# Writing out the groups of attention as straight code in a kernel of expert layers and causal attention

### What does this kernel compute?

```python
x = x + 0.5 * ffn(layernorm(x), gate_w, gate_b, expert_w, expert_b)
x = x + attn(layernorm(x), Wq_down, Wk_down, Wv_down, ...)
x = x + 0.5 * ffn(layernorm(x), gate_w, gate_b, expert_w, expert_b)

# ffn: 8 experts, each weighted by how often a top-2 gate chose it
gate = einsum('bsd,ed->bse', x, gate_w) + gate_b
counts = histogram of top_k(gate, 2) over all tokens
out = einsum('bseh,e->bsh', relu(einsum('bsd,ehd->bseh', x, expert_w) + expert_b), counts) / total

# attn: 16 heads of size 8, q and k with a rotated half
scores = where(causal, einsum('bhqd,bhkd->bhqk', q, k) / sqrt(8), -inf)
y = einsum('bhqk,bhkd->bhqd', softmax(scores), v)
return y.transpose(0, 2, 1, 3).reshape(b, t, c) @ Wc
```

### What was edited?

The loops over groups 1 to 12 go away on all five engines. Their groups are written out with constants in the place of registers, and run straight on into groups 13 to 15. The work of a group, its order and its waits are the same. All engines have the same edit; that of SyncE, VectorE and GpSimd, then that of TensorE and ScalarE:

```diff
-LOOPS = 4
...
             group(0, 0, first=True)
-            with sp.Fori(0, LOOPS) as it:
-                for r in (1, 2, 3):
-                    group(N_RING * it + r, r % N_RING)
-            for n in range(N_RING * LOOPS + 1, N_GROUP):
+            for n in range(1, N_GROUP):
                 group(n, n % N_RING)
...
             group(0, 0, 0, first=True)
-            with pe.Fori(0, LOOPS) as it:
-                for r in (1, 2, 3):
-                    group(N_RING * it + r, r % N_RING, it + r // N_RING)
-            for n in range(N_RING * LOOPS + 1, N_GROUP):
+            for n in range(1, N_GROUP):
                 group(n, n % N_RING, n // N_RING)
```

More of the change, by code:

```diff
@@ L606, in _ @@
             group(0, 0, first=True)
-            with pool.Fori(0, LOOPS) as it:
-                for r in (1, 2, 3):
-                    group(N_RING * it + r, r % N_RING)
-            for n in range(N_RING * LOOPS + 1, N_GROUP):
+            for n in range(1, N_GROUP):
                 group(n, n % N_RING)
@@ L697, in _ @@
             group(0, 0, 0, first=True)
-            with act.Fori(0, LOOPS) as it:
-                for r in (1, 2, 3):
-                    group(N_RING * it + r, r % N_RING, it + r // N_RING)
-            for n in range(N_RING * LOOPS + 1, N_GROUP):
+            for n in range(1, N_GROUP):
                 group(n, n % N_RING, n // N_RING)
```

### What does the profiler show before the change?

How to read it: one execution, slowest core, us unless ns; L and a number is a source line. 1 busy time by engine, 2 the same in 40 slices (tenths; PEclk the granted TensorE clock), 3 DMA queues, 4 the chain that set the end, 5 groups by cost and what they waited for, 6 DMA issues and landing times.

```text
span 762.3 us, 15535 instructions
## 1 busy us (share of the span) xinstructions
PE 668.4 (88%) x4660; PEld 314.1 (41%) x4660; DVE 608.3 (80%) x1261; ACT 374.2 (49%) x725; POOL 151.9 (20%) x218
## 2 busy tenths in 40 slices
PE   2998887968999999799987999699999998776997
PEld 2964434533343333243332443234343323573443
DVE  6568888989898978598985998688798954556887
ACT  2510002551277757477765777477677786420000
POOL 4070112651021111122110222021222121300000
PEclk9999998995599989899996999899999999855999
DMA  8000000353101101101011011101011023110011
GB/s 282 5 0 0 1 0 0 130 174 110 36 10 52 39 16 51 44 13 51 33 25 48 19 37 51 34 21 48 19 39 51 5 63 117 29 41 0 1 55 55
DMA packets 34082, 34.41 MB, mean 45 GB/s; under 512 B 9952, under 2 KB 24544, under 8 KB 34016
## 3 DMA queue, kind: packets, MB, share of 16 engines
q1 hardware_dynamic: 34016, 33.50, 14.6%
HBM read 22.11 MB, written 10.75 MB: 43 GB/s over the span
## 4 chain that ended last, share of the span: by engine, by line
PE 58%; DVE 13%; SPq 11%; issue 7%; DMA 6%; ACT 3%; POOL 1%; DVEq 1%; ACTq 0%; POOLq 0%
PE bank L1136 14%; PE bank L1033 13%; PE bank L1117 11%; SPq L398 8%; PE bank L1104 8%; DVE pmax L900 5%; DMA den<-y_sb 4%; PE bank L990 3%; ACT prob L691 3%; SPq L418 2%; PE bank L982 2%; PE bank L1100 2%; DVE stats L723 2%; PE bank L1043 1%; DVE prob L849 1%
## 5 line engine op out<-in xcount | busy, mean ns | idle before, releaser
L900 DVE TENSOR_REDUCE pmax<-bank 128x1 f32<-128x512 f32 (+2 forms) x576 | 359.7, 681 | 56.1 <-PE bank L1104 53.1
L691 ACT ACTIVATE prob<-bank 128x512 f32<-128x512 f32 x576 | 310.3, 605 | 160.1 <-PE bank L1117 157.6
L1104 PE MATMUL bank<-stack_k,stack_q 48*128 48x128 bf16 (+2 forms) x1280 | 211.9, 280 | 8.9 <-DVE pmax L900 6.6
L1117 PE MATMUL bank<-stack_q,stack_k 50*128 50x512 bf16 (+3 forms) x768 | 192.3, 340 | 28.1 <-issue 16.1
L1136 PE MATMUL bank<-prob,v_st 128*32 128x512 f32 (+3 forms) x1536 | 170.4, 517 | 0.5 <-POOL prob L597 0.5
L597 POOL TENSOR_SCALAR_AFFINE_SELECT prob<-prob 128x512 f32<-128x512 f32 x128 | 79.4, 638 | 395.2 <-ACT prob L691 395.2
L1104 PEld LDWEIGHTS bank<-stack_k,stack_q 48*128 48x128 bf16 x1280 | 91.8, 99 | 86.6 <-DVE pmax L900 52.4
L1033 PE MATMUL bank<-xnt_all,ews 128*128 128x512 f32 x256 | 118.3, 620 | 8.0 <-DVE acc_odd L813 4.5
L1117 PEld LDWEIGHTS bank<-stack_q,stack_k 50*128 50x128 bf16 x768 | 57.0, 95 | 165.5 <-ACT prob L691 131.2
L1033 PEld LDWEIGHTS bank<-xnt_all,ews 128*128 128x128 f32 x256 | 50.0, 199 | 70.5 <-issue 57.5
L626 ACT COPY xnt<-bank 128x512 f32<-128x512 f32 x24 | 14.0, 585 | 96.0 <-PE bank L982 95.9
(11 more groups left out here) (92 smaller groups left out, 400.2 us busy)
## 6 DMA issues: line engine op xcount, KB each, us to landing
parts_dram<-parts SPq DMA_DIRECT2D x16, 384.0 KB, 3.5
stack_q<-parts_dram SPq DMA_DIRECT2D x32, 96.0 KB
stack_k<-parts_dram SPq DMA_DIRECT2D x32, 96.0 KB
x_sb<-x SPq DMA_DIRECT2D x4, 512.0 KB, 6.3
stack_q<-parts_dram SPq DMA_DIRECT2D x32, 64.0 KB
stack_k<-parts_dram SPq DMA_DIRECT2D x32, 64.0 KB
y_dram<-y_sb SPq DMA_DIRECT2D x64, 32.0 KB
y_sb<-y_dram SPq DMA_DIRECT2D x8, 256.0 KB, 2.9
```

Source lines behind the costliest of these rows:

```text
L691: nc.scalar.activation(prob[:, s % N_PBUF, :], st_ps[s % N_RING][:], ACT.Exp, scale=SCALE).then_inc(exp_done, 1)
L900: ins = nc.vector.tensor_reduce(pmax[:, j, qt:pieces[-1][0] + 1:step, c:c + 1], work[w][:].rearrange("p (a t) -> p a t", t=tiles * P), AX. ...
L1104: ins = nc.tensor.matmul(work[w][:, col:col + tiles * P], stack_q[r][rows, j // 2, qt * P:(qt + 1) * P], stack_k[r][rows, j // 2, k0 * P:( ...
L1117: ins = nc.tensor.matmul(st_ps[s % N_RING][:, col:col + w], stack_k[r][rows, j // 2, kt * P:(kt + 1) * P], stack_q[r][rows, j // 2, q:q + ...
```

### How long did it take before?

| | before |
|---|---|
| median of three runs | 766.2 us |
| the profiled execution, its own time | 765.14 us |
| its span in the trace | 762.3 us |
| instructions in the span | 15,535 |
| TensorE busy (matmuls) | 668.4 us, 88% |
| VectorE busy | 608.3 us, 80% |
| ScalarE busy | 374.2 us, 49% |
| GpSimd busy | 151.9 us, 20% |
| mean granted TensorE clock | 0.915 |

### What was expected?

The prediction took TensorE to bound the attention groups, with idle edges between trips on the path. From 766.2 us it took 16.1 us of idle time and 2 us of slow clock: 748.1 us, range 740 to 759 us.

### What happened to the run time?

The kernel now needs 3.7% less time.

| | before | after |
|---|---|---|
| median | 762.6 us (758.1 to 768.2, 4 runs) | 734.3 us (733.4 to 735.2, 4 runs) |
| ratio to the kernel before, 95% interval | | 0.963 (0.955 to 0.971) |
| span in the trace | 762.3 us | 733.5 us |
| instructions in the span | 15,535 | 13,127 |
| TensorE busy | 668.4 us | 657.9 us |

What follows compares the result with a forecast made beforehand.

Steps and rivals of the forecast that it cites:

- The idle time at the edges: Three edges between four loop trips: PE idle on "issue" with no other engine working, 16.1 us in all, on the path.
- Straight code feeding PE at full rate: Straight groups after the loop, 580 to 602 us: PE busy 21.26 of 22.00 us at clock 1.00.
- the term for the clock: Lower granted clock after each edge's gap: 0.5 to 1 us more for each edge, about 2 us.
- fewer register operations are worth nothing visible: Register operations that the change removes from the loop: no visible gain, no time in the sum.
- as the clock falls without an edge too, not all of it returns: Clock 0.91 from 252 to 280 us without an edge, so not all time lost to lower clock comes back.
- the groups as bound by TensorE: Attention groups, second trip of 80.7 us: TensorE busy 77.34, VectorE 71.44, ScalarE 60.40 us; the change leaves this work.
- The way to end slower: Code fetch lags during stack loads; PE stops some 5.4 us in each of twelve groups: 815 us; slower by over 2%: 0.05.

### Why was the prediction right in its direction and wrong in its size?

The forecast was 748 us in a range of 740 to 759; measured were 734.3 us, 13.7 us under it. Of these, 3.6 us are the time of before, which was forecast from 766.2 us and came out at 762.6. The other 10.1 us are the change itself: it gave 28.3 us in the place of 18.2.

**The main cause.** TensorE's branch back to the top of the loop is the largest part. With the loop on TensorE alone, all other engines straight, the kernel took 757.5 us against 734.3 with straight code everywhere, so it costs 23.2 us. It does so in two ways. At each of the three edges between four trips TensorE waits for code, 16.1 us in all in the kernel before and 16.6 us with TensorE's loop alone. And each stop is followed by a stretch at half clock in which PE works slowly, which makes the other 7 us.

**The idle time at the edges was right.** The prediction took 16.1 us of idle PE as lying on the path, and the wait is gone. Straight code feeding PE at full rate was right too: after the change PE has no wait on "issue" in the groups.

**The step that failed first is the term for the clock.** It was put at about 2 us, 0.5 to 1 us for each edge, from one batch of eight matmuls that took 1.93 us in place of 1.06. That counts one batch, not the length of the stretch. Three stretches of the kernel before, one behind each edge (start:end, us, busy us of PE, PEld, DVE, ACT and POOL, granted clock, DMA share, GB/s):

```profile
317.40:323.00 5.60, 5.60 (x27) 1.62 (x26) 3.13 (x6) 3.32 (x7) 0.64 (x1) 0.54 0.24 78
403.90:416.00 12.10, 12.06 (x68) 4.33 (x71) 7.58 (x15) 7.27 (x15) 0.64 (x1) 0.55 0.19 53
492.30:498.00 5.70, 5.52 (x28) 1.66 (x28) 3.39 (x6) 3.73 (x8) 0.64 (x1) 0.62 0.22 73
```

They make 5.2, 10.9 and 4.3 us at half clock with PE at work, 20.4 us. What that costs was measured in three kernels, and it is 6 to 8 us for three stops, not 2. With the loop on TensorE alone the kernel was 23.2 us slower than straight code, for 16.6 us of idle time: 6.6 us more than the idle time. Straight code in which TensorE was stopped three times for 5.6 us by a fill on GpSimd took 758.9 us, 24.6 more for 16.9 us of idle time: 7.7 us. With stops of 3.0 us it was 749.4 us, 15.1 more for 8.9 us: 6.2 us. The two kernels stopped by GpSimd have neither a branch nor late code at their stops, so it is the idle time that brings the slow work.

**The second step that failed is "fewer register operations are worth nothing visible", and with it the inference that, as the clock falls without an edge too, not all of it returns.** That it falls without an edge was right, but in the profiled pair this part returned as well. With the loop on SyncE alone the kernel took 743.3 us, 9.0 more than straight code and 7.5 more than with the loop on ScalarE, VectorE and GpSimd, though SyncE computes nothing. With its addresses from registers, SyncE's twelve stack loads of a group take 10.38 us in the place of 8.73, and the denominators are issued behind them. VectorE reads those between the maxima and waits for them; PE waits for the maxima. The kernel before shows this in a place that the prediction used as evidence of a fall of its own accord, the stretch from 252 to 280 us with a clock of 0.91:

```profile
270.93 0.35 DVE L946 RECIPROCAL rec<-den 128x32 f32<-128x32 f32 x1 [1.49 <-DMA den<-y_sb]
```

```profile
271.89 0.39 PE L1104 MATMUL bank<-stack_k,stack_q 48*128 48x512 bf16 x1 [1.06 <-DVE pmax L900]
```

```profile
274.00:282.00 8.00, 8.00 (x66) 3.19 (x63) 5.76 (x12) 4.10 (x8) 1.22 (x2) 0.57 0.01 3
```

VectorE waits 1.49 us for the denominators, PE 1.06 us for VectorE, and from 274.7 us PE works at half clock for 6.9 us. After the change the wait at this place is 0.38 us, and the clock stays at 1.00:

```profile
269.55 0.35 DVE L936 RECIPROCAL rec<-den 128x32 f32<-128x32 f32 x1 [0.38 <-DMA den<-y_sb]
```

The prediction took the groups as bound by TensorE from the busy times of the engines, in which a wait for SyncE can't appear. The page of before shows it in the chain of work that ended last: there the stack loads (L398) have 8% of the span and the denominators 4%.

```profile
PE bank L1136 14%; PE bank L1033 13%; PE bank L1117 11%; SPq L398 8%; PE bank L1104 8%; DVE pmax L900 5%; DMA den<-y_sb 4%; PE bank L990 3%; ACT prob L691 3%; SPq L418 2%; PE bank L982 2%; PE bank L1100 2%; DVE stats L723 2%; PE bank L1043 1%; DVE prob L849 1%
```

After the change the two have 1% each.

**The sum again, for the profiled pair.** Of the 32.2 us that the twelve groups gave, 16.1 are idle time at the edges, 4.0 other idle time of PE, and 12.1 PE's shorter busy time for the same instructions. These 12.1 us go with 30.7 us at half clock: 20.4 behind the edges, 6.9 and 3.4 behind two waits for denominators. That is 0.39 us for each, so by this estimate the edges' part is 8 us and that of the two waits 4 us. The price is not a constant: it was 0.26 us behind the three stops made by GpSimd, and 0.48 us in one group of a kernel whose loop has a single trip. The medians give the parts as 23.2 us for TensorE's loop, and 6 to 9 us for SyncE's: 9.0 us when it is the only loop, 7.5 us against the loops of the three others, and 6.0 us between TensorE straight alone (741.8 us) and TensorE and SyncE straight (735.8 us). Together that is 29 to 32 us, a little over the 28.3 us measured.

**The way to end slower did not come.** It was that straight code would be fetched too late in each group. TensorE's code came in 36 packets of 16 KB over the whole run, ten fewer than before, and PE never waited for one in the groups.

**What stays open.** Behind the groups the kernel after is 3.1 us longer in the profiled pair, with a mean clock of 0.87 against 0.89 there; no run looked into it. Why some waits for denominators are followed by half clock and others aren't isn't settled. In the groups of the eleven traces there are 22 waits of PE of 0.40 to 1.39 us for VectorE's maxima behind such a wait. Ten are followed by half clock within 3 us, among them one of 0.40 us in a kernel with constants for all of SyncE's addresses, and twelve are not, among them one of 1.18 us in the kernel with two trips. No stretch at half clock in the groups lacks either an edge, a stop or such a wait ahead of it; but no run took one wait away by itself. Nor was the part of SyncE's issue time that is registers, beside that of its branches, measured by itself.

### What carries over to other kernels?

Look at each engine's own branch instruction before costing a loop: here TensorE's in attention lasted 3.5 us and was followed by a second wait of 3 us, while those of its shorter loops lasted 0.24 us at most and the other engines' some 50 ns. When a stop of TensorE is removed, count the stretch at half clock behind it as well, by its length in the granted clock and not by one instruction; here each stop of 5.5 us cost about 8. And an engine that only issues transfers can hold the fastest one: follow what is queued behind its slow issues to the first instruction that waits for it in order.

### What did the runs show of the hardware that was not expected?

A loop that ran on SyncE alone made the kernel 9.0 us slower (743.3 against 734.3 us), with waits of VectorE for the denominators of up to 1.8 us.

Waits of PE of about one microsecond and less were followed within 3 us by a stretch at half clock of 3.4 to 6.9 us, though not each of them: 1.06 us at 271.9 us in the kernel before, 1.35 us at 429.2 us with only SyncE in its loop. Straight code with stops of 3.0 us had half clock behind all three of them.

At a taken branch of TensorE its weight loads waited twice, 3.06 and 3.07 us at the first edge, and one packet of code came in each of the two waits.
